# A graph layer's node loop: turned x loaded from ScalarE's queue, moments and aggregation moved ahead

### What does this kernel compute?

```python
h = relu((x - mean) / sqrt(var + 1e-5))          # x: 50000 x 512, f32
msgs = h[src]                                    # 12500 edges, dst sorted
summed = segment_sum(msgs, dst, 50000)
neighbor_mean = summed / max(deg, 1)
out = x + relu(concat([h, neighbor_mean]) @ w.T) # w: 512 x 1024
```

### Which lines change?

The load of turned x for group g + 3 is issued by ScalarE after it has waited for the centring of group g, just ahead of its rounding of group g, and no longer by SyncE between the load of x and the store. In ScalarE's step the moments of group g + 2 come ahead of the rounding in tile 0, and no longer in tile 1. In VectorE's step of tile 2, root and aggregation come ahead of the edge part; in tile 1, the statistics come ahead of the remainder.

```diff
 # SyncE, node_group
                 load_group(b, ks)
-                if g_inside(it, s + 3):
-                    sp.wait_ge(n_centered, it * XR + s + 1)
-                    load_turned(it, s + 3)
...
 # ScalarE
+            def load_turned(it, g):
+                u, rows = g_shape(it, g)
+                act.dma_start(x_turned[:, g % 3, :, 0:u * rows],
+                              xt[bass.ds(it * XR + g, 1), :, :, 0:u * rows].rearrange("a p c n -> p (a c) n")).then_inc(xt_loaded[g % 3], 16)
...
                     act.wait_ge(n_product, it * NB + (g - 1) * U)
+                if g_inside(it, g + 3):
+                    load_turned(*later((it, g), XR, 3))
                 nc.scalar.activation(h_hi[:, g % 2, :, 0:u * rows], ps_c[:, :, 0:u * rows], ACT.Relu).then_inc(n_hi, 1)
...
                 if k % U == 0:
+                    n_moments(it, k // U + 2)
                     n_high(it, k // U + 1)
-                if k % U == 1:
-                    n_moments(it, k // U + 2)
                 if k % U == U - 1:
                     n_sqrt(it, k // U + 2)
...
 # VectorE, node_step
+                if k % U == U - 1:
+                    stats = it * (XR * 2) + (k // U + 3) * 2
+                    dve.wait_ge(n_stats, min(stats, 2 * NG - 1) if isinstance(it, int) else stats)
+                    n_root_step(it, k // U + 1)
+                    n_aggr_step(it, k // U + 2)
                 if not (is_first(it) and k == 0):
                     n_edge_part(it, k - 1)
...
+                n_stats_step(it, k + 2 * U)
                 if k % U == 1:
                     n_low(it, k // U + 1)
-                n_stats_step(it, k + 2 * U)
                 if k % U == U - 1:
-                    stats = it * (XR * 2) + (k // U + 3) * 2
-                    dve.wait_ge(n_stats, min(stats, 2 * NG - 1) if isinstance(it, int) else stats)
-                    n_root_step(it, k // U + 1)
-                    n_aggr_step(it, k // U + 2)
                     n_chain_step(it, k // U + 1)
                     n_scale_step(it, k // U + 1)
```

More of the change, by code:

```diff
@@ L325, in load_turned @@
             def load_turned(it, g):
-                if not g_inside(it, g):
-                    return
-                it, g = later((it, g), XR, 0)
                 u, rows = g_shape(it, g)
```

### What does the profiler show before the change?

The page is one execution under the profiler, slowest core; times in us unless marked ns, Lnnn a source line. Parts: engine busy times, 40 slices in busy tenths (PEclk is TensorE's granted clock), DMA queues, the critical chain, the costliest instruction groups (busy, mean ns, idle before and its releaser), DMA issues.

```text
span 1607.4 us, 29436 instructions
## 1 busy us (share of the span) xinstructions
PE 1488.4 (93%) x6660; PEld 1171.4 (73%) x6660; DVE 1350.6 (84%) x3199; ACT 923.6 (57%) x1786; POOL 1157.4 (72%) x1221
## 2 busy tenths in 40 slices
PE   3999999988999999999999999999999999999997
PEld 2788888877877777777777777777777777777775
DVE  5999999977888887888888888888888888878885
ACT  2666666655655655555555565555555556555563
POOL 6777777707877777777777777777777777777776
PEclk9999999999999999999999999999999999999999
DMA  5676776765777888878888788888888878888884
GB/s 141 179 188 181 182 192 187 202 227 212 288 254 253 269 268 264 268 256 261 271 260 274 258 258 272 263 266 266 262 268 262 279 257 267 266 260 272 259 258 159
DMA packets 116510, 390.95 MB, mean 243 GB/s; under 512 B 34848, under 2 KB 35268, under 8 KB 116232
## 3 DMA queue, kind: packets, MB, share of 16 engines
q1 hardware_dynamic: 74056, 341.59, 63.9%
q0 software_dynamic: 42432, 49.12, 12.9%
HBM read 341.71 MB, written 128.39 MB: 292 GB/s over the span
## 4 chain that ended last, share of the span: by engine, by line
POOL 32%; issue 32%; PE 19%; DMA 11%; DVE 2%; POOLq 2%; ACT 1%; SPq 1%; DVEq 0%; ACTq 0%
POOL xe L541 19%; POOL d_all L552 11%; DMA out<-d_all 8%; PE ps_a L1174 5%; PE ps_a L1175 5%; PE ps_a L1177 5%; PE ps_h L1210 2%; POOL node_idx L521 1%; DMA edge_rows<-a_out 1%; DVE agg L1006 1%; POOLq L541 1%; DVE ps_c L924 1%; POOLq L550 1%; DMA slot_of_node<-edge_idx 0%; DMA x_turned<-xt 0%
## 5 line engine op out<-in xcount | busy, mean ns | idle before, releaser
L552 POOL TENSOR_TENSOR d_all<-d_all,a_out 128x512 f32<-128x512 f32 x391 | 504.8, 1291 | 245.4 <-ACT a_out L721 232.5
L541 POOL DMA_INDIRECT xe<-edge_rows,node_idx x391 | 397.0, 1015 | 67.8 <-issue 39.0
L721 ACT ACTIVATE a_out<-a_out,n_small 128x512 f32<-128x512 f32 x391 | 281.3, 719 | 275.7 <-DVE a_out L1115 275.7
L1174 PE MATMUL ps_h<-w_hi,h_hi 128*128 128x512 f32 x1044 | 424.5, 407 | 0.0
L1175 PE MATMUL ps_h<-w_lo,h_hi 128*128 128x512 f32 x1044 | 413.1, 396 | 0.0
L631 ACT ACTIVATE h_hi<-ps_c 128x1536 fp32r<-128x1536 f32 x131 | 189.6, 1447 | 239.4 <-DVE ps_c L924 239.4
L924 DVE TENSOR_TENSOR ps_c<-x_turned,ps_m 128x1536 f32<-128x1536 f32 x131 | 229.6, 1752 | 104.6 <-DMA x_turned<-xt 102.2
L1177 PE MATMUL ps_h<-w_hi,h_lo 128*128 128x512 f32 x1044 | 286.4, 396 | 0.0
L935 DVE SCALAR_TENSOR_TENSOR h_lo<-ps_c,h_hi 128x1536 fp32r<-128x1536 f32 x131 | 229.0, 1748 | 37.4 <-ACT h_hi L631 37.1
L1177 PEld LDWEIGHTS ps_h<-w_hi,h_lo 128*128 128x128 f32 x1044 | 196.2, 188 | 48.3
L1175 PEld LDWEIGHTS ps_h<-w_lo,h_hi 128*128 128x128 f32 x1044 | 197.0, 189 | 42.2
(11 more groups left out here) (102 smaller groups left out, 1972.5 us busy)
## 6 DMA issues: line engine op xcount, KB each, us to landing
d_all<-x SPq DMA_DIRECT2D x130, 768.0 KB, 4.6
x_turned<-xt SPq DMA_DIRECT2D x130, 768.0 KB, 6.9
out<-d_all SPq DMA_DIRECT2D x130, 768.0 KB, 8.2
edge_rows<-a_out SPq DMA_DIRECT2D x98, 256.0 KB, 3.6
xe<-edge_rows,node_idx POOLq DMA_INDIRECT x391, 6.2
d_all<-sorted_dst SPq DMA_DIRECT2D x16, 384.0 KB, 5.3
w_rows<-wt SPq DMA_DIRECT2D x2, 1024.0 KB, 10.9
xe<-x,edge_idx POOLq DMA_INDIRECT x98, 5.1
```

What stands on the lines that cost most here:

```text
L541: pool.indirect_dma_start(gathered[0:rows, r, :], None, a_dram, bass.IndirectOffsetOnAxis(node_idx[0:rows, (k // U) % 3, k % U:k % U + 1], 0),
L552: nc.gpsimd.tensor_tensor(place, place, y[0:rows, n_place(k), :], ALU.add).then_inc(n_added, 1)
L721: nc.scalar.activation(y[0:rows, n_place(k), :], y[0:rows, n_place(k), :], ACT.Relu, scale=n_small[0:rows, (k // U) % 3, 4, k % U:k % U + ...
L1174: nc.tensor.matmul(ps[0:rows, :], hi[:, c, 0:rows], w_hi[:, w0 + c, :], start=(c == 0), stop=False)
```

### What were the times without the change?

| | before |
|---|---|
| median of 3 runs | 1607.96 us (1607.03 to 1612.6) |
| profiled execution, own time | 1609.18 us |
| span in the profile | 1607.4 us |
| TensorE matmul busy | 1488.4 us (93%) |
| VectorE busy | 1350.6 us (84%) |
| GpSimd busy | 1157.4 us (72%) |
| ScalarE busy | 923.6 us (57%) |
| granted clock | 0.997 |
| L721, ReLU, x391, mean of one | 719 ns |
| L924, centring, x131, mean of one | 1752 ns; idle before it 104.6 us, 102.2 of it ended by the load of `x_turned` |
| L935, remainder, x131, mean of one | 1748 ns |
| DMA issue to landing, median, 768 KB each | x 4.6 us, turned x 6.9 us, out 8.2 us |

### What did the forecast say?

SyncE's store cycle was taken to bound the kernel at 9.52 us per group, then a ScalarE and VectorE loop of 8.85 us plus the issue, about 9.25; over about 128 groups this saves 35 us: 1573 us, range 1535 to 1610.

### What happened to the run time?

New time over old: 0.9881, so faster.

| | before | after |
|---|---|---|
| median | 1608.01 us | 1589.97 us (1588.98 to 1590.15, 4 runs) |
| ratio to before | | 0.9881, 95% interval 0.9862 to 0.99 |
| profiled execution, own time; span | 1609.18; 1607.4 us | 1590.15; 1588.2 us |
| TensorE / VectorE / ScalarE / GpSimd busy | 93 / 84 / 57 / 72% | 94 / 84 / 58 / 73% |
| centring of group 0 to that of group 12 | 113.0 us (9.42 per group) | 115.1 us (9.59) |

The last three rows are differences of start times of VectorE's centring in the timeline, and they account for the 19.2 us of span: 22.9 us gained over 114 groups, 2.1 us lost over the first twelve, 1.8 us lost ahead of group 0, and 0.2 us won at the end (54.16 against 53.94).

What follows compares the result with a forecast made beforehand.

Steps and rivals of the forecast that it cites:

- SyncE's cycle as the bound before, and turned x as its hold on compute: Node loop, SyncE's queue: 7.8 us store wait per group, then three issues; centring waits for turned x's load.
- the cycle itself would shorten to about 8.9 us by one issue of 0.6: SyncE's queue: taking one issue out shortens its cycle by some 0.6 us, to about 8.9, and centring stops waiting.
- The new loop across ScalarE and VectorE at 9.25 us per group: Node loop: moved moments stand between last ReLU and rounding; terms sum to 8.85 us, the issue on ScalarE comes on top.
- The least certain term, the issue on ScalarE: ScalarE, ahead of the rounding: 0.34 us, perhaps half a microsecond with its registers, partly under the last moment operation.
- The saving, (9.52 - 9.25) x 128 = 35 us: Node loop: period falls from 9.52 to about 9.25 us over about 128 groups, saving 35 us, so 1573 us.
- TensorE's wait for the aggregation could go: TensorE: its 0.67 us idle per group can go with the aggregation ahead of the edge part.
- TensorE's floor, said to be 8.85 us and 1523 us in time: Node loop: TensorE alone would allow about 8.85 us per group; if it sets the pace, 1523 us.
- The strongest way to the other side: Issue and register work hold ScalarE 0.8 us in full; loop 9.65 us, time 1625 us; slower was given 0.14.

### Why was the prediction right, and which terms were off?

**The main cause.** The change took one bound away and built another just below it. Before, the pace was the cycle on SyncE's queue: a store lands, three transfers are issued, the next store among them. Storing only a third of the bytes, with the rest of the output left unwritten, took that kernel from 1608 to 1511 us; the same cut left the changed kernel at 1587. The volume of traffic was not the bound: with the moments put back behind the rounding the changed kernel moved 286 GB/s, against 266 before. After, the pace is a loop across ScalarE and VectorE that holds the moved moments and the load's issue: with the moments put back behind the rounding, the time was 1523 us instead of 1590; with the issue alone put behind the rounding, 1534. So the change gave away part of what moving the load had won: that load alone is worth 48 us, the whole change 18.

**SyncE's cycle as the bound before, and turned x as its hold on compute: right.** VectorE's wait for turned x, 0.9 us per group before, is gone after. With the load alone moved to ScalarE's queue the time was 1561 us; with the new order alone and the load left on SyncE's queue, 1606 us. All of the gain came from the load. That the cycle itself would shorten to about 8.9 us by one issue of 0.6 fits one run: with the moments put back, groups took 8.88 us, SyncE waited 7.7 us per group for its store and almost never for GpSimd. No run cut the store of that kernel, so whether the cycle set its pace is open.

**The new loop across ScalarE and VectorE at 9.25 us per group: right.** The sum of edge part, ReLU, moments, issue, rounding, remainder, edge part and chain came out as 9.22 us. From the rounding's start to the next group's last edge part it was 5.40 us (1011.74 to 1017.14), as forecast. The least certain term, the issue on ScalarE, was taken at about 0.4: the rounding started 0.39 us after the end of the last moment operation, and the issue cost 0.48 us in all (the distance between the starts of the two fell from 0.59 to 0.11 us when the issue went behind the rounding).

**The saving, (9.52 - 9.25) x 128 = 35 us: too large, and this is the step that failed in size.** It was 18 us by the medians. In the span: 9.58 - 9.38 = 0.20 us over 114 groups, 22.9 us, less 3.9 us lost ahead of and in the first twelve groups, plus 0.2 at the end. Two terms explain most of it.

- The turn of the loop was left out. Each program loop holds six groups. In the changed kernel the periods of VectorE are 9.22 to 9.25 us, with one of about 9.31, and in every sixth group 9.89: 0.66 us more, or 0.11 on the mean. A few single longer periods (up to 11.17) add 0.03, and the mean is 9.38 instead of 9.25. The extra time lies between VectorE's chain and the last edge part, as in the lines below. In the kernel before, with SyncE's cycle as the pace, no such sixth period stands out. That it is the turn is read from the timeline, where it comes back in the kernels whose periods are regular (9.72 against 9.00 with the load alone moved); no run changed the loop's length.
- Not every group had something to gain. At the start, where the loop's first six groups are unrolled, the kernel before took 8.56 to 9.04 us per group in eight groups, as its stores, issued over 3 us behind the loads, landed in about 4.5 us at first (issued at 392.76, the next load at 397.25). SyncE's cycle took hold once the stores went out within 1.4 us behind both loads (the store issued at 453.90 was the first; the next load came 9.07 us later). In these groups the new loop, 8.95 us and more, was a loss.

The chain's last operation and the centrings at a turn of the loop, in the changed kernel:

```profile
858.59 1.75 DVE L923 TENSOR_TENSOR ps_c<-x_turned,ps_m 128x1536 f32<-128x1536 f32 x1
...
866.89 0.16 DVE L910 TENSOR_TENSOR n_small<-has_edges,ps_a 128x3 f32<-128x3 f32 x1
867.82 0.75 DVE L1114 SCALAR_TENSOR_TENSOR a_out<-xe,n_small,ps_a 128x512 f32<-128x512 f32 x1 [0.77 <-DVE n_small L910]
868.48 1.75 DVE L923 TENSOR_TENSOR ps_c<-x_turned,ps_m 128x1536 f32<-128x1536 f32 x1
```

Against these, the pace before was slightly slower than was counted: 9.58 us over the long stretch, and not 9.52. That offset part of the turn's cost, by luck.

**TensorE's wait for the aggregation could go: only in part.** It fell from 0.67 to 0.44 us per group, as TensorE was still faster than the loop and had to wait somewhere. The whole new order was worth nothing with the load on SyncE's queue. With the load on ScalarE's queue and the moments in their old place, VectorE's two moves together (aggregation ahead of the edge part, statistics ahead of the remainder) took the time from 1561 to 1523 us. No run parts the two, but the trace points to the statistics: with the load alone moved, TensorE's wait was already down to 6.9 us in 44 groups, while VectorE's remainder waited 0.83 us per group for the rounding; with the statistics (0.6 us) in that gap it waited 0.23.

**TensorE's floor, said to be 8.85 us and 1523 us in time:** where TensorE was busy without a gap it took 8.73 us per group, so the floor was set 0.12 us too high, and a kernel at it took 1511 us.

**The strongest way to the other side,** an issue that holds ScalarE for 0.8 us, didn't come about: it was 0.48.

### What carries over to other kernels?

When a queue's in-order chain is the pace, taking one transfer out of it pays at once; but look next at what the other edits of the same change put into the loop that comes second: here that loop became the new time. Work that fills an engine's idle time is free only if it ends before what the engine was idle for: 2.0 us of moments in a gap of 2.0 us looked free, and cost 67 us once the event they had waited for came earlier. Where an engine issues a transfer between two instructions of a critical loop, try the issue behind the second, where here it ran under that instruction and saved 56 us; and the time of one turn of a rolled loop belongs in any sum of periods.

### What did the runs show of the hardware?

- A DMA issue on ScalarE's queue took 0.34 us and cost 0.48 us ahead of an activation, and nothing that shows when it followed one (it started 0.14 us after the activation did). The Trainium skill (DMA: Bandwidth & Descriptors, Issuing engines are not separate DMA queues) says that spreading issues over engines only saves the time to initiate, usually small beside the transfer. Here moving one load's issue to another engine saved 48 us of 1609, as it lay in the chain that set the pace.
- A store of 768 KB landed in about 4.5 us where it was issued over 3 us behind the loads, and in 8.3 us at the median where it followed two loads of that size within 1.4 us on the same queue. The kernel before went from the first pattern to the second within its first dozen groups and stayed there.
- In the four kernels with the load on ScalarE's queue and the store in full, every sixth period of VectorE, where its rolled loop turns, was 0.64 to 0.72 us longer than the shortest ones that recur. That the turn is the cause is read from this regularity.
- SyncE's wait per group, 7.8 us before and 8.15 after, looked like the same bound in both. Only the cut of the store told a wait that sets the pace (97 us) from one that follows it (3 us).
